# Later reciprocals of the softmax denominators, by block number, in a fused attention and feed-forward layer

## The chip, the cores and the metric

The kernel runs on the 8 cores of one Trainium2 chip. Each core takes two of the 16 sequences and runs the same program; no core waits for another. The metric is the device time of the slowest core in microseconds (us), lower is better. PE is the matrix engine, ACT the scalar engine, DVE the vector engine, POOL the GpSimd engine and SP the queue that starts most transfers.

## What is computed

One pre-norm transformer layer on x of shape (16, 2048, 1024): attention with 16 heads of width 64 under a causal mask, then a feed-forward part, each with its residual.

```python
x = x + attn(layernorm(x), w_q, w_k, w_v, w_o)
x = x + ffn(layernorm(x), rail_maker, rail_up_proj, w_cproj)

# attn: logits = q k^T / 8, causal mask, softmax over keys, times v, times w_o
# ffn:  two small block-diagonal products, exact gelu, out = h @ w_cproj.T (16384 -> 1024)
```

## The kernel before

A core handles its sequences s = 0 and 1 one after the other, and each has an attention stage and a feed-forward stage. Attention goes by pairs of heads, p = 0 to 7. A pair is computed in 40 steps (`NST`, table `STEPS`): block b of 512 queries, b = 0 to 3, meets key tile kt of 128 keys, kt = 0 to 4b+3. The last four key tiles of a block are its diagonal: they are narrower (512, 384, 256 and 128 queries), and their probabilities are masked. Counted by t from 0, block 0 is t = 0 to 3, block 1 is t = 4 to 11 (its diagonal t = 8 to 11), block 2 is t = 12 to 23 (diagonal 20 to 23), block 3 is t = 24 to 39 (diagonal 36 to 39).

For one step the engines do this. PE computes scores into `psS` (line 493). ACT takes the exponential into one of four tiles `pt` (line 703). On a diagonal tile DVE multiplies a 128x256 part of `pt` by a mask (`mask`, line 916), and PE waits for that (`p_mask`). PE multiplies with the values into `psA` (`values`, line 523), two steps behind the scores; the first tile of a block is three steps behind. The other heads' columns of `vs` are ones, so that `psA` holds numerators and denominators together.

Between these, PE works off a list of fillers planned by step (`PLAN`): the K, Q and V projections of the next pair and small sums (lines 432, 438, 443). K is evicted by ACT (line 681), Q and V by DVE (lines 868, 873, 874). POOL squares each K and Q tile (line 1015). In pair 6 there are fewer fillers, and in pair 7 they are V and the output projection (line 466).

When a block ends, at step e, this follows. At step e+2 DVE copies the numerators out of `psA` into `nt` (`num_out`, lines 923 and 924) and ACT the denominators into `dt` (`den_out`, lines 713 and 714); both free `psA`, and PE waits for both before the next block's first values. The reciprocal of the 128x512 denominators is four instructions of 128 columns (`den_reciprocal`, line 929), one per step, at e+3 to e+6. After the fourth, POOL multiplies `nt` by `dt` into `avt`, in bf16 (`product`, line 1031). `nt` and `dt` have two buffers each, so that the copies of block n wait for the product of block n-2 (`avt_ev`). `avt` is read by the output projection in pair 7 and behind it.

Every engine runs its instructions in the order in which its function issues them. On DVE a step issues, in this order: the mask of the step before, evictions of projection units that ended in this step, `num_out`, the reciprocals. On POOL a step issues squares and weight loads first, then a transfer of feed-forward weights at t = 6 and 26 (sequence 0 only), then the product.

Of the kernel before, what the change touches and what calls it, by code (L numbers as in the profile page):

```python
# [15 lines left out]
NPAIR = 8  # L16
# [3 lines left out]
STEPS = [(b, kt) for b in range(4) for kt in range(4 * b + 4)]  # L20
# [54 lines left out]
def plan(s):  # L75

    if s == 0:
        names = ["K0", "Q0", "V0", "K1", "Q1", "K2", "Q2", "K3", "Q3", "NK0", "NQ0", "NX0", "BC0"]
        before = whole([(nm[:-1], s, 0, int(nm[-1])) for nm in names])
    else:  # L80
        before = pair_items(s, 0)
    by_step = []
    for p in range(NPAIR - 1):
        items = pair_items(s, p + 1)
        if s == 0 and p == 0:

            items = whole([("V", 0, 0, i) for i in range(1, 4)]) + items + whole([("RL", 0, 0, i) for i in range(8)])
        total = sum(UNIT_COST[u[0]] for u, j in items)
        width = [512 - 128 * max(0, kt - 4 * b) for b, kt in STEPS]
        chunks = [[] for _ in STEPS]  # L90
        done, t, upto = 0.0, 0, width[0] / sum(width)
        for u, j in items:

            while done / total >= upto and t < NST - 1 and (j == 0 or u[0] not in ("NK", "NQ")):
                t += 1
                upto += width[t] / sum(width)
            chunks[t].append((u, j))
            done += UNIT_COST[u[0]]
        by_step += chunks
    own = [[] for _ in STEPS]  # L100
    for i in range(96):
        own[i // 8].append((("V", s, 7, 1 + i // 32), i % 32))
    for i in range(64):
        own[12 + i * 12 // 64].append((("O", s, 0, i // 8), i % 8))
        own[24 + i * 8 // 64].append((("O", s, 1, i // 8), i % 8))
    for i in range(32):
        own[32 + i * 8 // 32].append((("O", s, 2, i // 8), i % 8))

    own[35] += [(("M", s, 1, 0), j) for j in range(8)]
    own[38] += [(("E", s, 1, 0), j) for j in range(8)]  # L110
    by_step += own
    behind = [("O", s, 2, ec) for ec in range(4, 8)] + [("O", s, 3, ec) for ec in range(4)]
    behind += [("M", s, 1, 1)] + [("O", s, 3, ec) for ec in range(4, 8)] + [("E", s, 1, 1)]
    return before, by_step, whole(behind)
# [8 lines left out]
}  # L123

PLAN = [plan(0), plan(1)]


UID = {}
# [46 lines left out]
def build_program():  # L175
# [193 lines left out]
    def block_index(s, it):  # L369

        if 0 <= it < NIT and it % NST in BLOCK_END:
            return (s * NPAIR + it // NST) * 4 + BLOCK_END[it % NST]
        return None
# [450 lines left out]
    def vector(dve):  # L824
# [135 lines left out]
        for s in range(2):  # L960
            before, by_step, behind = PLAN[s]
            for u in ends(before):

                if s == 1 or u[0] not in ("Q", "V"):
                    unit(u)
            for it in range(NIT + 2):
                if it >= 1 and (it - 1) % NST in DIAG and it - 1 < NIT:
                    mask(s, it - 1)
                if it < NIT:
                    for u in ends(by_step[it]):  # L970
                        unit(u)
                bi = block_index(s, it - 2)
                if bi is not None:
                    num_out(bi)
                for r in range(4):
                    bi = block_index(s, it - 3 - r)
                    if bi is not None:
                        den_reciprocal(bi, r)
            for j, u in enumerate(ends(behind)):
                if j < 4:  # L980
                    den_reciprocal((s + 1) * NPAIR * 4 - 1, j)
                unit(u)
                if 4 <= j < 8:
                    normed((s, 1, 0), 2 * j - 8, 2)
            for u in range(NU):
                for ec in range(NCH):
                    n = (s * NU + u) * NCH + ec
                    g, tt = UNITS[u]
                    xx = xbuf[:, ec * 2048 + tt * 512:ec * 2048 + tt * 512 + 512]
                    dve.wait_ge(c_mm, n + 1)  # L990
                    dve.tensor_add(xx, xx, cbank(u * NCH + ec)).then_inc(c_add, 1)  # L991
                    if u == 0:
                        normed((s, 1, 1), ec, 1)
                    if ec == 0 and u - 1 in FF_NORMS[s]:
                        squares(FF_NORMS[s][u - 1])
                    if ec == 5 and u - 1 in FF_NORMS[s]:
                        variance(FF_NORMS[s][u - 1], lbank, l_var)
                    if u - 2 in FF_NORMS[s]:
                        normed(FF_NORMS[s][u - 2], ec, 1)


    def gpsimd(gp):
# [53 lines left out]
        for s in range(2):  # L1056
            before, by_step, behind = PLAN[s]
            for i in range(2):
                vv = vs[i].ap().rearrange("p (t c) -> p t c", c=256)
                gp.memset(vv[:, :, 64:192], 1.0).then_inc(ones_set, 1)  # L1060
            if s == 0:
                first_products(0)
                first_products(1)
            for u in ends(before):
                if s == 0 and (u[0], u[3]) == ("Q", 0):
                    first_products(2)
                if s == 0 and (u[0], u[3]) == ("K", 1):
                    first_products(3)
                unit(u)
            if s == 0:  # L1070
                gp.dma_start(mkb[:], mkT).then_inc(mkup_in, 16)
                gp.dma_start(upb[:], upT).then_inc(mkup_in, 16)
            for it in range(NIT):
                p, t = divmod(it, NST)
                for u in ends(by_step[it]):
                    unit(u)
                if s == 0 and t in (6, 26):
                    i = 2 * p + (t == 26)
                    if i >= 4:
                        gp.wait_ge(wcp_st[i % 4], 16 * (i // 4))  # L1080
                    gp.dma_start(wcpb[i], wcp[i]).then_inc(wcp_st[i % 4], 16)
                if s == 0 and p == 0 and t == 16:
                    gp.dma_start(wob, wo).then_inc(wob_st, 16)
                bi = block_index(s, it - 6)
                if bi is not None:
                    product(s, bi)
            product(s, (s + 1) * NPAIR * 4 - 1)
            if s == 0:
                for u in range(NU):
                    if u in FF_NORMS[s] and FF_NORMS[s][u][1] == 0:  # L1090
                        staged_casts(FF_NORMS[s][u])
                gp.wait_ge(r_mm, 2 * NU)
                for kind in ("K", "Q", "V"):
                    w_load(kind, NPAIR)
                gp.wait_ge(c_mm, NU * NCH)
# [145 lines left out]
```

## Time and profile before

| | |
|---|---|
| time, median of 2 runs | 3045.51 us (3017.64 and 3073.38) |
| the profiled execution: time, span of its slowest core | 3022.78 us, 3021.2 us |
| spans of its eight cores | 3007.6 to 3021.2 us |
| PE busy, share of the span | 2944.2 us, 97% |
| DVE busy | 1463.5 us, 48% |
| ACT busy | 1413.8 us, 47% |
| POOL busy | 287.0 us, 10% |
| chain that ended last, by engine | PE 92%, DVE 3%, issue 2%, ACT 2%, DMA 1% |

The attention stages run from about 77 to 560 us and from about 1600 to 2045 us of the span; the rest is almost all feed-forward work, in which DVE has no reciprocals and POOL no products. A row of a timeline gives the start, the time that the merged instructions took, the engine, the line and the tiles (out<-in), the number of merged instructions, and in brackets the idle time ahead and who ended it. Some matmul records can be missing from a trace.

### The profile page before, as it was taken

The page shows a single profiled execution, that of the slowest core. Times are in us where ns is not written, and L with a number is a line of the kernel's source. Part 1 is how long each engine was busy: PE and PEld are TensorE (multiplying, and loading weights), DVE is VectorE, ACT ScalarE, POOL GpSimd, SP SyncE. Part 2 cuts the span into 40 slices and gives each one's busy share as a digit, 9 for nine tenths or more (in the row PEclk, how much of TensorE's full clock was granted, in tenths as well). Part 3 has the DMA queues.
Part 4 walks back from the last instruction along what each step waited for, and adds up shares of the span by engine and source line. Part 5 has one row for each costly group of instructions (what it writes and reads, how often), then busy time and mean ns, then how long its engine had stood idle before and what let it go on. Part 6 is the DMA issues. An engine that isn't in the chain of part 4 may idle for free.

```text
span 3021.2 us, 44318 instructions; the slowest of 8 cores (3007.6 to 3021.2 us)
## 1 busy us (share of the span) xinstructions
PE 2944.2 (97%) x16000; PEld 1260.0 (42%) x16000; DVE 1463.5 (48%) x2412; ACT 1413.8 (47%) x1947; POOL 287.0 (10%) x307
## 2 busy tenths in 40 slices
PE   7899999999999999999999999999999999999999
PEld 3434434344444444444443444343444444444444
DVE  5465565674454533333336565557633333333333
ACT  4699998542233322222229999974322222222221
POOL 3233231000001000000022223200000000000000
PEclk9999999999999999999999999999999999999999
DMA  4956667103223101100170110011010001001003
GB/s 130 116 88 102 92 95 126 57 1 101 81 67 113 59 29 43 42 29 29 48 224 12 18 15 15 8 43 56 29 56 29 29 32 53 28 29 56 28 29 112
DMA packets 41556, 177.29 MB, mean 59 GB/s; under 512 B 4418, under 2 KB 4548, under 8 KB 35396
## 3 DMA queue, kind: packets, MB, share of 16 engines
q1 hardware_dynamic: 32788, 124.90, 12.1%
q0 software_dynamic: 8560, 49.55, 11.6%
q8 instruction: 138, 2.26, 0.3%
q14 instruction: 70, 0.57, 0.1%
HBM read 206.16 MB, written 53.48 MB: 86 GB/s over the span
## 4 chain that ended last, share of the span: by engine, by line
PE 92%; DVE 3%; issue 2%; ACT 2%; DMA 1%; POOL 0%; SPq 0%; DVEq 0%; POOLq 0%; ACTq 0%
PE psA L639 39%; PE psF L639 19%; PE psA L523 8%; PE psF L432 8%; PE psS L493 6%; PE psF L438 4%; PE psF L466 3%; PE psS L545 3%; DMA stg<-xt 1%; PE psS L572 1%; PE psF L560 1%; DVE nt L924 1%; ACT pt L703 1%; DVE nt L923 0%; PE psF L443 0%
## 5 line engine op out<-in xcount | busy, mean ns | idle before, releaser
L639 PE MATMUL psA<-hT,wff 128*128 128x512 bf16 x5472 | 1253.7, 380 | 0.0
L721 ACT ACTIVATE hT<-psS 128x2048 bf16<-128x2048 f32 x256 | 480.5, 1877 | 1266.3 <-PE psS L545 1266.2
L991 DVE TENSOR_TENSOR xbuf<-xbuf,psA 128x512 f32<-128x512 f32 x684 | 470.0, 687 | 721.4 <-PE psA L639 721.4
L639 PEld LDWEIGHTS psA<-hT,wff 128*128 128x128 bf16 x5472 | 521.9, 98 | 644.8 <-issue 39.6
L703 ACT ACTIVATE pt<-psS,bias 128x512 bf16<-128x512 f32 (+3 forms) x1280 | 709.5, 629 | 113.6 <-PE psS L493 104.4
L639 PE MATMUL psF<-hT,wff 128*128 128x512 bf16 x2720 | 643.4, 379 | 0.0
L991 DVE TENSOR_TENSOR xbuf<-xbuf,psF 128x512 f32<-128x512 f32 x340 | 233.7, 687 | 355.8 <-PE psF L639 355.8
L639 PEld LDWEIGHTS psF<-hT,wff 128*128 128x128 bf16 x2720 | 259.2, 98 | 320.2 <-issue 19.0
L523 PE MATMUL psA<-pt,vs 128*128 128x512 bf16 (+3 forms) x1280 | 331.2, 349 | 27.9 <-DVE pt L916 13.1
L929 DVE RECIPROCAL dt<-dt 128x128 f32<-128x128 f32 x256 | 231.6, 930 | 6.2 <-ACT dt L714 5.2
L493 PE MATMUL psS<-qs,ks 64*128 64x512 bf16 (+3 forms) x1280 | 230.5, 356 | 2.6 <-ACT pt L703 2.3
L523 PEld LDWEIGHTS psA<-pt,vs 128*128 128x128 bf16 x1280 | 112.2, 98 | 134.2 <-issue 44.8
L916 DVE TENSOR_TENSOR pt<-pt,mask 128x256 bf16<-128x256 bf16 x256 | 87.3, 345 | 154.6 <-ACT pt L703 152.3
L438 PE MATMUL psF<-wv,ln 128*128 128x128 bf16 x2048 | 158.4, 222 | 0.0
L493 PEld LDWEIGHTS psS<-qs,ks 64*128 64x128 bf16 x1280 | 61.9, 93 | 228.4 <-issue 220.1
L432 PE MATMUL psF<-ln,wk 128*128 128x512 bf16 x512 | 145.6, 387 | 5.2 <-DVE ln L952 3.7
L432 PE MATMUL psF<-ln,wq 128*128 128x512 bf16 x512 | 150.1, 383 | 0.0
L438 PEld LDWEIGHTS psF<-wv,ln 128*128 128x128 bf16 x2048 | 117.0, 98 | 48.8 <-issue 44.6
L466 PE MATMUL psF<-avt,wot 128*128 128x512 bf16 x512 | 122.3, 380 | 9.7 <-ACT rs L668 3.4
L1031 POOL TENSOR_TENSOR avt<-nt,dt 128x512 bf16<-128x512 f32 x64 | 81.2, 1269 | 322.1 <-DVE dt L929 322.0
L545 PE MATMUL psS<-ln,rails 32*128 32x512 bf16 x1024 | 101.0, 384 | 1.0 <-ACT hT L721 1.0
L1015 POOL TENSOR_TENSOR sqk<-ks 128x512 bf16<-128x512 bf16 x64 | 66.5, 1038 | 206.1 <-ACT ks L681 206.1
(82 smaller groups left out, 1188.6 us busy)
## 6 DMA issues: line engine op xcount, KB each, us to landing
wff<-wcpb SPq DMA_DIRECT2D x32, 2048.0 KB, 7.9
wcpb<-wcp POOLq DMA_DIRECT2D x16, 2048.0 KB, 19.8
xbuf<-xt SPq DMA_DIRECT2D x16, 1024.0 KB, 14.0
stg<-xt SPq DMA_DIRECT2D x64, 256.0 KB, 4.2
y<-xbuf SPq DMA_DIRECT2D x64, 256.0 KB, 2.4
wk<-wqkv POOLq DMA_DIRECT2D x16, 256.0 KB, 4.3
wq<-wqkv POOLq DMA_DIRECT2D x16, 256.0 KB, 5.6
wv<-wqkv POOLq DMA_DIRECT2D x16, 256.0 KB, 4.0
```

Of the source, the lines that this page charges most:

```text
L432: mm = pe.matmul(ps, w[:, 128 * j:128 * j + 128], lnt[s][:, j * 2048 + i * 512:j * 2048 + i * 512 + 512], start=(j == 0), stop=end)
L438: mm = pe.matmul(ps[:, 128 * tt:128 * tt + 128], lnt[s][:, tok:tok + 128], wv[:, 128 * c:128 * c + 128], start=(c == 0), stop=(c == 7))
L466: mm = pe.matmul(ps, wot[1 - slot(s, 7)][:, 1024 * j + 128 * i:1024 * j + 128 * i + 128], avt[s][:, j * 2048 + p * 512:j * 2048 + p * 512 ...
L493: mm = pe.matmul(psS[:, (T % 2) * 1024 + 512 * hh + 512 - w:(T % 2) * 1024 + 512 * hh + 512], ks[sl][64 * hh:64 * hh + 64, 128 * kt:128 * ...
L523: mm = pe.matmul(psA[:, 512 * hh + 512 - w:512 * hh + 512], vs[sl][:, 256 * kt + 128 * hh:256 * kt + 128 * hh + 128], pt[T % 4][:, 512 * h ...
L545: mm = pe.matmul(psS[:, 512 * t:512 * t + 512], rails[32 * t:32 * t + 32, 128 * G:128 * G + 128], ln2[s][32 * t:32 * t + 32, c * 2048 + tt ...
L639: mm = pe.matmul(cbank(u * NCH + ec), wff_of(s, g)[:, 1024 * ec + 128 * f:1024 * ec + 128 * f + 128], hT[u % 2][:, 512 * f:512 * f + 512], ...
L703: ex = act.activation(pt[T % 4][:, 512 * hh + 512 - w:512 * hh + 512], psS[:, (T % 2) * 1024 + 512 * hh + 512 - w:(T % 2) * 1024 + 512 * h ...
L721: act.activation(hT[u % 2][:, 2048 * h:2048 * h + 2048], psS[:], AF.Gelu).then_inc(gelu, 1)
L916: dve.tensor_tensor(pv, pv, mask2.ap().rearrange("p (h q) -> p h q", h=2), ALU.mult).then_inc(p_mask, 1)
L929: dve.reciprocal(dt_[bi % 2][:, 128 * r:128 * r + 128], dt_[bi % 2][:, 128 * r:128 * r + 128]).then_inc(d_rc, 1)
L991: dve.tensor_add(xx, xx, cbank(u * NCH + ec)).then_inc(c_add, 1)
```

## The change

The first reciprocal of a block starts 9, 5, 3 or 5 steps behind its end for blocks 0, 1, 2 and 3, where it was 3 for all; the three others follow step by step as before, and the product goes with the fourth. In pair 7, and for block 3 of pair 6, it stays at 3. So in pairs 0 to 6 block 0's reciprocals go from t = 6..9 to t = 12..15 and its product from 9 to 15; block 1's from t = 14..17 to 16..19 and its product from 17 to 19; block 2's stay at t = 26..29; and block 3's go from t = 2..5 of the next pair to t = 4..7, and its product from 5 to 7 (pairs 0 to 5). The number of instructions, their shapes and their waits are as before.

```diff
+def after_block(p, b):
+    if p == NPAIR - 1 or (p == NPAIR - 2 and b == 3):
+        return 3
+    return (9, 5, 3, 5)[b]
...
+RECIPS = {}
+PRODUCTS = {}
+for _p in range(NPAIR):
+    for _b in range(4):
+        _end = _p * NST + max(i for i, (b, kt) in enumerate(STEPS) if b == _b)
+        for _r in range(4):
+            RECIPS.setdefault(_end + after_block(_p, _b) + _r, []).append((_p, _b, _r))
+        PRODUCTS.setdefault(_end + after_block(_p, _b) + 3, []).append((_p, _b))
...
-                for r in range(4):
-                    bi = block_index(s, it - 3 - r)
-                    if bi is not None:
-                        den_reciprocal(bi, r)
+                for p, b, r in RECIPS.get(it, []):
+                    if (p, b) != (7, 3):
+                        den_reciprocal((s * NPAIR + p) * 4 + b, r)
...
-                bi = block_index(s, it - 6)
-                if bi is not None:
-                    product(s, bi)
+                for p2, b2 in PRODUCTS.get(it, []):
+                    if (p2, b2) != (7, 3):
+                        product(s, (s * NPAIR + p2) * 4 + b2)
```

DVE at the start of a pair (pair 1 of sequence 0; every pair up to 5 has the same kinds of rows), before: from the mask of t = 1 to the first mask of block 1's diagonal. `dt1` is block 3 of the pair before, `dt0` block 0 of this one.

```order
L916 TENSOR_TENSOR pt1_77<-pt1_77,mask2_99 128x2x128
L929 RECIPROCAL dt1_81<-dt1_81 128x128
L916 TENSOR_TENSOR pt2_78<-pt2_78,mask2_99 128x2x128
L929 RECIPROCAL dt1_81<-dt1_81 128x128
L916 TENSOR_TENSOR pt3_79<-pt3_79,mask2_99 128x2x128
L929 RECIPROCAL dt1_81<-dt1_81 128x128
L923 COPY nt0_82<-psA 64x512
L924 COPY nt0_82<-psA 64x512
L929 RECIPROCAL dt1_81<-dt1_81 128x128
L868 CAST qs0_66<-psF 128x512
L929 RECIPROCAL dt0_80<-dt0_80 128x128 x3
L916 TENSOR_TENSOR pt0_76<-pt0_76,mask2_99 128x2x128
```

The same stretch of the changed kernel:

```order
L935 TENSOR_TENSOR pt1_77<-pt1_77,mask2_99 128x2x128
L935 TENSOR_TENSOR pt2_78<-pt2_78,mask2_99 128x2x128
L935 TENSOR_TENSOR pt3_79<-pt3_79,mask2_99 128x2x128
L948 RECIPROCAL dt1_81<-dt1_81 128x128
L942 COPY nt0_82<-psA 64x512
L943 COPY nt0_82<-psA 64x512
L948 RECIPROCAL dt1_81<-dt1_81 128x128
L887 CAST qs0_66<-psF 128x512
L948 RECIPROCAL dt1_81<-dt1_81 128x128 x2
L935 TENSOR_TENSOR pt0_76<-pt0_76,mask2_99 128x2x128
```

Block 3's reciprocals left the masks of t = 1 to 3 and stand where block 0's stood; block 0's are gone from this stretch.

DVE at the end of block 1 of the same pair, before, from the mask of t = 11 on:

```order
L916 TENSOR_TENSOR pt3_79<-pt3_79,mask2_99 128x2x128
L868 CAST qs0_66<-psF 128x512
L923 COPY nt1_83<-psA 64x512
L924 COPY nt1_83<-psA 64x512
L929 RECIPROCAL dt1_81<-dt1_81 128x128 x3
L868 CAST qs0_66<-psF 128x512
L929 RECIPROCAL dt1_81<-dt1_81 128x128
```

and in the changed kernel:

```order
L935 TENSOR_TENSOR pt3_79<-pt3_79,mask2_99 128x2x128
L887 CAST qs0_66<-psF 128x512
L948 RECIPROCAL dt0_80<-dt0_80 128x128
L942 COPY nt1_83<-psA 64x512
L943 COPY nt1_83<-psA 64x512
L948 RECIPROCAL dt0_80<-dt0_80 128x128 x3
L948 RECIPROCAL dt1_81<-dt1_81 128x128
L887 CAST qs0_66<-psF 128x512
L948 RECIPROCAL dt1_81<-dt1_81 128x128 x3
```

A reciprocal of block 0 now stands ahead of the copies that free `psA` for block 2, and three more between them and block 1's own.

POOL from the first square of the pair's fillers to the third, before:

```order
L1015 TENSOR_TENSOR sqk_89<-ks0_68 128x512
L1031 TENSOR_TENSOR avt_0_46<-nt1_83,dt1_81 128x512
L1015 TENSOR_TENSOR sqq_90<-qs0_66 128x512
L1081 DMA wcpb<-wcp 64x16384
L1015 TENSOR_TENSOR sqk_89<-ks0_68 128x512
L1031 TENSOR_TENSOR avt_0_46<-nt0_82,dt0_80 128x512
```

and in the changed kernel:

```order
L1033 TENSOR_TENSOR sqk_89<-ks0_68 128x512
L1033 TENSOR_TENSOR sqq_90<-qs0_66 128x512
L1099 DMA wcpb<-wcp 64x16384
L1049 TENSOR_TENSOR avt_0_46<-nt1_83,dt1_81 128x512
L1033 TENSOR_TENSOR sqk_89<-ks0_68 128x512
```

Block 3's product moved behind the first Q square and stands just ahead of the second K square; block 0's product left this stretch for t = 15.

## Rows read from the trace of the kernel before

**Rows 1.** Busy us of PE, PEld, DVE, ACT, POOL: pair 1; pair 6.

```profile
156.50:211.50 55.00, 53.54 (x367) 22.75 (x367) 32.63 (x61) 50.74 (x95) 15.97 (x17) 1.00 0.62 92
431.20:483.00 51.80, 49.22 (x297) 18.52 (x298) 30.13 (x55) 49.57 (x95) 14.31 (x14) 1.00 0.56 87
```

**Rows 2.** Waits, whole span: who waited for whom, us, times, longest.

```profile
PE psA L523 <- DVE pt L916: 13.1, 17, 1.3
PE psA L523 <- DVE nt L924: 7.3, 11, 0.7
```

**Rows 3.** Groups by line: busy us, mean ns, idle before.

```profile
L929 DVE RECIPROCAL dt<-dt 128x128 f32<-128x128 f32 x256 | 231.6, 930 | 6.2 <-ACT dt L714 5.2
```

**Rows 4.** Timeline, the wait at the start of pair 2.

```profile
210.31 0.69 DVE L924 COPY nt<-psA 64x512 f32<-64x512 f32 x1
211.04 0.29 DVE L916 TENSOR_TENSOR pt<-pt,mask 128x256 bf16<-128x256 bf16 x1
211.50 0.92 PE L523 MATMUL psA<-pt,vs 128*128 128x512 bf16 x4 [0.72 <-DVE pt L916]
```

**Rows 5.** Timeline, masks that overlap a POOL instruction.

```profile
212.69 1.03 POOL L1015 TENSOR_TENSOR sqk<-ks 128x512 bf16<-128x512 bf16 x1 [6.10 <-ACT ks L681]
213.18 0.70 DVE L916 TENSOR_TENSOR pt<-pt,mask 128x256 bf16<-128x256 bf16 x1
...
221.86 1.28 POOL L1031 TENSOR_TENSOR avt<-nt,dt 128x512 bf16<-128x512 f32 x1
222.45 1.04 DVE L916 TENSOR_TENSOR pt<-pt,mask 128x256 bf16<-128x256 bf16 x2 [0.44 <-ACT pt L703]
```

**Rows 6.** Timeline, the first two diagonal tiles of block 1, pair 2.

```profile
216.62 3.58 ACT L703 ACTIVATE pt<-psS,bias 128x512 bf16<-128x512 f32 x6
218.09 2.56 DVE L929 RECIPROCAL dt<-dt 128x128 f32<-128x128 f32 x3
220.57 0.23 DVE L916 TENSOR_TENSOR pt<-pt,mask 128x256 bf16<-128x256 bf16 x1
220.81 1.04 POOL L1015 TENSOR_TENSOR sqk<-ks 128x512 bf16<-128x512 bf16 x1 [0.40 <-ACT ks L681]
221.47 0.59 PE L523 MATMUL psA<-pt,vs 128*128 128x512 bf16 x2
221.72 0.29 DVE L916 TENSOR_TENSOR pt<-pt,mask 128x256 bf16<-128x256 bf16 x1
222.38 0.49 PE L523 MATMUL psA<-pt,vs 128*128 128x384 bf16 x2
```

**Rows 7.** Timeline, the end of block 1, pair 2.

```profile
225.53 0.68 DVE L923 COPY nt<-psA 64x512 f32<-64x512 f32 x1 [1.00 <-PE psA L523]
227.56 1.03 PE L523 MATMUL psA<-pt,vs 128*128 128x512 bf16 x4
```

**Rows 8.** Timeline, diagonal of block 2, pair 2.

```profile
236.40 0.59 POOL L1005 DMA_DIRECT2D wk<-wqkv  x1
237.86 0.29 DVE L916 TENSOR_TENSOR pt<-pt,mask 128x256 bf16<-128x256 bf16 x1 [0.95 <-ACT pt L703]
239.08 0.49 PE L523 MATMUL psA<-pt,vs 128*128 128x384 bf16 x2
```

**Rows 9.** Timeline of pair 6, first diagonal tile of blocks 1 and 2.

```profile
438.93 1.05 POOL L1015 TENSOR_TENSOR sqq<-qs 128x512 bf16<-128x512 bf16 x1
440.36 0.29 DVE L916 TENSOR_TENSOR pt<-pt,mask 128x256 bf16<-128x256 bf16 x1 [0.21 <-ACT pt L703]
441.07 0.59 PE L523 MATMUL psA<-pt,vs 128*128 128x512 bf16 x2
...
454.72 1.04 POOL L1015 TENSOR_TENSOR sqk<-ks 128x512 bf16<-128x512 bf16 x1 [1.82 <-ACT ks L681]
455.85 0.29 DVE L916 TENSOR_TENSOR pt<-pt,mask 128x256 bf16<-128x256 bf16 x1 [4.41 <-ACT pt L703]
456.61 0.59 PE L523 MATMUL psA<-pt,vs 128*128 128x512 bf16 x2
```

## The prediction, made before the changed kernel ran

> **What bounds the kernel now.** I read the chain that ended last first (92% PE), then the busy time by stretch, then the waits, and last the timeline of single pairs. Only the attention stages hold anything that the change moves. There one pair (its window is taken from the fourth step on) takes 55.0 us, of which PE is busy 53.54 and ACT 50.74; pair 6, with fewer fillers, takes 51.80 us with 49.22 and 49.57 [rows 1]. DVE is busy 32.63 us of 55 and POOL 15.97. So PE sets the pace, ACT is close behind it (ahead of it in pair 6), and what DVE or POOL do costs time only where PE stands before a value product, line 523, and waits for them.
>
> The waits view names all of that: 13.1 us in 17 waits for a mask and 7.3 us in 11 for the numerator copies [rows 2], 20.4 us in the whole span, 0.7% of it. That is a first bound on any gain: 2% of the time is 60 us.
>
> The timeline shows what makes these waits. At the start of pair 2 the numerator copy of block 3 ends at 211.00, the mask of t = 1 follows at once at 211.04, ends at 211.33, and PE starts at 211.50 after 0.72 us of idleness [rows 4]. The mask is late because the copies stand ahead of it; the reciprocals stand behind it, before the change as after. The hand-over from a mask's end to PE is 211.50 - 211.33 = 0.17 us; I use it below. No wait of PE in this pair has a reciprocal just ahead of it on DVE.
>
> **The change, part by part.**
>
> *Work.* Nothing is added: 256 reciprocals of 0.93 us, 231.6 us [rows 3], 64 products and 256 masks before and after. At 32.63 us of 55 DVE has room for them in any place: nothing.
>
> *Block 3's reciprocals leave the masks of t = 2 and 3.* They covered no wait of PE: that of [rows 4] comes before the first of them. Gain: 0. Their two last now stand where two of block 0's three stood [rows 6]: three took 2.56 us from 218.09, so two end at about 219.84, and the mask behind them is free earlier than before.
>
> *Block 0's four leave block 1's diagonal, with their product.* Of this product the trace shows a price, but a covered one. A mask alone takes 0.29 us. The mask that began at 213.18 while POOL squared until 213.72 ended at 213.88, and two masks that began at 222.45 under the product of 221.86 to 223.14 took 1.04 us together, not 0.58 [rows 5]. So a mask stands until POOL's instruction is over and ends 0.16 us behind it. PE's values for these two tiles did not wait, so that the gain is again 0. Where block 0's product goes, t = 15, there is no mask.
>
> The Trainium skill has this as a rule (SBUF — State Buffer, section "Who interferes with whom"): a DVE instruction with two SBUF inputs contends with a GpSimd instruction that reads SBUF, for its whole length, and whoever issues first makes the other wait. The trace agrees [rows 5]. By this rule alone the moved products should be looked at for the masks that they now meet, and where the mask is first, nothing is lost. That speaks against this change, and it is worked out here from rows:
>
> *Block 3's product moves from t = 5 to t = 7, up to block 1's first diagonal masks.* Pairs 1 to 5 of both sequences, 10 times: the last reciprocal ends at about 219.84, the product of 1.28 us runs from about 219.90 to 221.18. The exponentials of t = 8 end at 216.62 + 3.58 = 220.20, so the mask of t = 8 comes under it, ends at 221.18 + 0.16 = 221.34, and PE can start at 221.51, where it started at 221.47: 0.04 us. The K square, which ran at 220.81, now runs behind the product, 221.18 to 222.22, and the mask of t = 9, ready at 221.72, ends at 222.38. PE could start at 222.55 and did start at 222.38 [rows 6]: 0.17 us. Together 10 x 0.2 = 2 us.
>
> *The same in pair 6, twice.* Its Q square ends at 438.93 + 1.05 = 439.98; the product follows to 441.26, the mask of t = 8 (begun at 440.36 before) ends at 441.42, PE at 441.59 in place of 441.07 [rows 9]: 0.52 us.
>
> *Block 1's product moves from t = 17 to t = 19, behind the K square and the load of `wk`.* In pairs 0 to 5 it runs from 236.40 + 0.59 = 236.99 to 238.27; the mask of t = 21 (237.86) ends at 238.43, PE is there at 239.08 [rows 8]: 0.5 us of room, 0. Pair 6 has no load of `wk`: the product starts right behind the K square at 455.76, the mask that began at 455.85 ends at 455.76 + 1.28 + 0.16 = 457.20, PE at 457.37 in place of 456.61 [rows 9]: 0.76 us. It hangs on 0.09 us who is first. Both terms of pair 6: 2 x (0.52 + 0.76) = 2.6 us.
>
> *One reciprocal of block 0 ahead of block 1's numerator copies.* DVE was idle 1.00 us before the copy at 225.53, and the reciprocal takes 0.93 to 0.95: it fits. Behind it the copies (0.68 + 0.69) end at 226.90, PE needs them at 227.56 - 0.17 = 227.39 [rows 7], so 0.49 us of lateness is free as well. 0. The seven others come behind the copies; 7 x 0.93 us and a Q eviction later it is about 234, before block 2's diagonal masks (the second of them at 237.86 [rows 8]).
>
> *Buffers.* `dt` and `nt` come free with the product. The latest is block 0's, at t = 15, needed for block 2's copies at t = 25; block 1's at t = 19 is needed at t = 41, block 3's at t = 7 for block 1's copies at t = 13. Six steps at least, of some 1.4 us each. 0. SP's and POOL's transfers of weights are passed by at most one product, 1.28 us. 0.
>
> Sum: 2 + 2.6 = about +4.6 us on the profiled 3022.78, of which pair 6 may take back a part, since ACT is busy 49.57 us of its 51.80 [rows 1]; I take +4. Both ends: 0, if every mask is first, and, if each moved product and the square behind it fell in full on PE, 24 x (1.28 + 1.04) = 56 us. By [rows 5 to 9] the truth is near the low end. The profiled 3022.78 lies 0.75% below the median of the two runs shown, 3045.51, and near the lower, 3017.64. From the middle of 3017.64 and 3022.78, 3020.2, I come to 3024 us.
>
> **The rivals.**
>
> *Nothing at all.* Masks come first or the lateness stays in the room: +0, 3020 us. For it: the estimates are 0.04 to 0.8 us a time and hang on tenths. Against: pair 6's 0.52 us does not hang on so little.
>
> *Faster.* A mask that no longer meets a reciprocal or product frees PE. For it: the waits for masks are the largest that PE has in this stage. If all of [rows 2] went, 20.4 us, 3000 us; if only the wait of [rows 4] at the starts of the 12 pairs concerned, 12 x 0.72 = 9 us, 3011 us. Against: the mask of rows 4 is behind the copies, and these wait for PE. It decides whether the reciprocal is ahead of the late mask; there it is not.
>
> *Slower by the reciprocal ahead of block 1's copies.* Place: t = 12, 14 times (pairs 0 to 6). If DVE's idle time there is taken already, the whole 0.95 us is late, less the 0.49 of room: 0.46 x 14 = 6 us more, 3030; with no room 13 us, 3037. It decides from 0.49 us of lateness on. Against: 1.00 us of idleness ahead of it.
>
> *Slower by POOL's lock in earnest.* The masks behind a late mask pile up, and POOL's own squares wait for masks in turn, which delays the sums of the fillers. Half of the 56 us: 28 us, 3048.
>
> **How the numbers follow.** The forecast (+1 to +8 us) 0.5, nothing 0.23, faster by waits of PE 0.12, the reciprocal ahead of the copies 0.08, the lock in earnest 0.07. None of these reaches 2%, about what a measurement of this kernel can tell from no change; for what I don't see I leave 0.02 faster and 0.03 slower, 0.95 within. The two runs shown differ by 1.8%, more than any term here, and the range must hold that: from 3008 (faster rival beside the lower run) to 3056 (the median shown, + 4, and a little). The likeliest case's own range, beside the profiled execution, is 3018 to 3031.
>
> **What would show it.** In pair 2 of the changed kernel: masks of t = 8 and 9 that take over 0.5 us beside a product on POOL, and a wait of PE of 0.1 to 0.3 us ahead of the values with 384 columns; in pair 6 two waits of 0.5 to 0.8. The waits of [rows 4], of 0.7 to 0.8 us, stand as before. No wait of PE for the copies at the end of block 1. The sum of PE's waits for masks grows from 13.1 us to about 18. A pair of 55.0 us becomes 55.2. Wrong: if PE's waits for masks fall, or if a pair becomes shorter than 54.9 us.

## The result

The changed kernel takes 3032.31 us (median of 11 runs), the kernel before 3022.86 us (median of 10). The ratio is 1.0032, with a 95% interval of 1.0022 to 1.0043: a small loss of about 9.7 us, clear of noise and far inside 2%. The ratio leaves out the executions in which the cores of a die ran at a lower granted clock, which the medians include, so that its 9.7 us differ a little from the 9.45 us between these. The two medians include the runs shown ahead of the prediction.

### The profile page after: what moved, and what is told of

It reads as the page before. It is cut to its first block, busy times and chain, and to the rows that moved or that the text cites. A ratio compares the mean times of both kernels' runs of the same rounds, so it can differ in the third digit from the quotient of the medians.

```text
span 3027.9 us, 44012 instructions; the slowest of 8 cores (3020.6 to 3027.9 us)
## 1 busy us (share of the span) xinstructions
PE 2919.9 (96%) x15694; PEld 1257.9 (42%) x16000; DVE 1492.5 (49%) x2412; ACT 1413.9 (47%) x1947; POOL 286.6 (9%) x307
## 4 chain that ended last, share of the span: by engine, by line
PE 88%; DVE 4%; ACT 3%; issue 3%; DMA 1%; POOL 0%; DVEq 0%; SPq 0%; POOLq 0%; ACTq 0%
PE psA L658 38%; PE psF L658 19%; PE psA L542 7%; PE psF L451 6%; PE psS L512 5%; PE psF L457 4%; PE psF L485 3%; PE psS L564 3%; ACT pt L722 2%; DVE pt L935 1%; DMA stg<-xt 1%; PE psS L591 1%; PE psF L579 1%; DVE nt L943 1%; DVE nt L942 0%
## 5 line engine op out<-in xcount | busy, mean ns | idle before, releaser
L658 PE MATMUL psF<-hT,wff 128*128 128x512 bf16 x2659 | 636.5, 379 | 4.7 <-issue 2.2
L542 PE MATMUL psA<-pt,vs 128*128 128x512 bf16 (+3 forms) x1219 | 317.7, 346 | 38.2 <-DVE pt L935 17.3
L948 DVE RECIPROCAL dt<-dt 128x128 f32<-128x128 f32 x256 | 228.1, 925 | 2.2 <-ACT dt L733 0.9
L935 DVE TENSOR_TENSOR pt<-pt,mask 128x256 bf16<-128x256 bf16 x256 | 114.6, 454 | 149.7 <-ACT pt L722 148.3
L451 PE MATMUL psF<-ln,wk 128*128 128x512 bf16 x480 | 138.7, 387 | 8.5 <-DVE ln L971 3.7
L1049 POOL TENSOR_TENSOR avt<-nt,dt 128x512 bf16<-128x512 f32 x64 | 81.1, 1267 | 284.6 <-DVE dt L948 283.6
```

What stands on the lines that cost most here:

```text
L451: mm = pe.matmul(ps, w[:, 128 * j:128 * j + 128], lnt[s][:, j * 2048 + i * 512:j * 2048 + i * 512 + 512], start=(j == 0), stop=end)
L542: mm = pe.matmul(psA[:, 512 * hh + 512 - w:512 * hh + 512], vs[sl][:, 256 * kt + 128 * hh:256 * kt + 128 * hh + 128], pt[T % 4][:, 512 * h ...
L658: mm = pe.matmul(cbank(u * NCH + ec), wff_of(s, g)[:, 1024 * ec + 128 * f:1024 * ec + 128 * f + 128], hT[u % 2][:, 512 * f:512 * f + 512], ...
L935: dve.tensor_tensor(pv, pv, mask2.ap().rearrange("p (h q) -> p h q", h=2), ALU.mult).then_inc(p_mask, 1)
L948: dve.reciprocal(dt_[bi % 2][:, 128 * r:128 * r + 128], dt_[bi % 2][:, 128 * r:128 * r + 128]).then_inc(d_rc, 1)
```

## The profile after

The page of the changed kernel, its busy times and the four groups that the change touches (lines 542, 948, 935 and 1049 are lines 523, 929, 916 and 1031 of before), busy us, mean ns and the idle time ahead of them:

```profile
PE 2919.9 (96%) x15694; PEld 1257.9 (42%) x16000; DVE 1492.5 (49%) x2412; ACT 1413.9 (47%) x1947; POOL 286.6 (9%) x307
...
L542 PE MATMUL psA<-pt,vs 128*128 128x512 bf16 (+3 forms) x1219 | 317.7, 346 | 38.2 <-DVE pt L935 17.3
...
L948 DVE RECIPROCAL dt<-dt 128x128 f32<-128x128 f32 x256 | 228.1, 925 | 2.2 <-ACT dt L733 0.9
L935 DVE TENSOR_TENSOR pt<-pt,mask 128x256 bf16<-128x256 bf16 x256 | 114.6, 454 | 149.7 <-ACT pt L722 148.3
...
L1049 POOL TENSOR_TENSOR avt<-nt,dt 128x512 bf16<-128x512 f32 x64 | 81.1, 1267 | 284.6 <-DVE dt L948 283.6
```

The masks' row on the page of the kernel before:

```profile
L916 DVE TENSOR_TENSOR pt<-pt,mask 128x256 bf16<-128x256 bf16 x256 | 87.3, 345 | 154.6 <-ACT pt L703 152.3
```

Reciprocals (228.1 us after 231.6 [rows 3]) and products (81.1 after 81.2) cost about what they did. The 256 masks went from 345 to 454 ns each, 27 us more in sum, though their number, shape and data are the same. PE has 306 matmul records fewer, which are missing records and no work saved: line 542 shows 1219 of its 1280.

The waits of the changed kernel, us, times, longest, answer to [rows 2]:

```profile
PE psA L542 <- DVE pt L935: 17.3, 29, 1.3
PE psA L542 <- DVE nt L943: 9.7, 11, 0.9
```

The first grew from 13.1 us in 17 waits to 17.3 in 29. The second only seems to have grown: it has 11 waits as before, and in each the first of four matmuls has no record ("x3" in place of "x4"), so that the wait is drawn 0.22 us too long; on core 6 of the same execution, where these records are there, it is 7.3 us in 11 again.

Waits alone don't add up to 9.7 us, so I laid the two timelines side by side: the start of each of the 640 pairs of score matmuls (line 493, now 512), of before and after. Outside pair 0 of sequence 0, whose length differs from core to core by up to 7 us, the distance between the kernels grows at three steps of a pair and hardly anywhere else. By the starts of the scores it is 0.14 us at t = 11, 0.13 us at t = 12 (in ten pairs, 1 to 5 of both sequences) and 0.42 us at t = 23 (0.66 in pair 6). Pair 6 also has 0.18 us at t = 11. Those scores stand right behind the values of t = 8, 9 and 20.

That gives a measure finer than the total time. Below, "pairs" is the time from the scores of t = 4 of pair 1 to those of t = 0 of pair 7 in sequence 0, plus that from t = 0 of pair 0 to t = 0 of pair 7 in sequence 1, the lowest of the eight cores for each. It was 321.33 + 381.14 = 702.5 us before and is 325.59 + 385.60 = 711.2 us now: +8.7 us of the 9.7.

The first two places, pair 2 (starts in this execution are 0.58 us later than in the rows of before), from the timelines of DVE, POOL and PE:

```profile
218.67 1.75 DVE L948 RECIPROCAL dt<-dt 128x128 f32<-128x128 f32 x2
220.63 1.27 POOL L1049 TENSOR_TENSOR avt<-nt,dt 128x512 bf16<-128x512 f32 x1
220.88 1.17 DVE L935 TENSOR_TENSOR pt<-pt,mask 128x256 bf16<-128x256 bf16 x1 [0.45 <-ACT pt L722]
221.87 1.08 POOL L1033 TENSOR_TENSOR sqk<-ks 128x512 bf16<-128x512 bf16 x1
222.20 0.59 PE L542 MATMUL psA<-pt,vs 128*128 128x512 bf16 x2
222.31 1.02 DVE L935 TENSOR_TENSOR pt<-pt,mask 128x256 bf16<-128x256 bf16 x2 [0.26 <-ACT pt L722]
223.24 0.48 PE L542 MATMUL psA<-pt,vs 128*128 128x384 bf16 x2
```

This answers to [rows 6]. Less 0.58 us the two reciprocals end at 219.84, as predicted. The mask of t = 8 waits for block 3's product and ends at 222.05, 0.15 us behind it; PE starts at 222.20, that is 221.62 on the old scale in place of 221.47. The mask of t = 9 waits for the square.

The third place, the diagonal of block 2 in the same pair, answers to [rows 8]:

```profile
236.27 1.04 POOL L1033 TENSOR_TENSOR sqk<-ks 128x512 bf16<-128x512 bf16 x1 [2.05 <-ACT ks L700]
237.25 0.59 POOL L1023 DMA_DIRECT2D wk<-wqkv  x1
237.48 2.03 DVE L935 TENSOR_TENSOR pt<-pt,mask 128x256 bf16<-128x256 bf16 x2 [2.39 <-ACT pt L722]
237.87 1.28 POOL L1049 TENSOR_TENSOR avt<-nt,dt 128x512 bf16<-128x512 f32 x1
239.45 0.59 PE L542 MATMUL psA<-pt,vs 128*128 128x512 bf16 x2 [0.27 <-DVE pt L935]
```

The mask of t = 20 begins 0.39 us ahead of the product and still ends behind it: PE, which waits for that mask, starts at 239.45, 0.30 us after the product's end at 239.15. This is the surprise of the case. Before the change the mask of t = 20 began in the same way, 0.2 us into the issue of the `wk` load (236.40 [rows 8]), and took 0.29 us:

```profile
236.62 0.29 DVE L916 TENSOR_TENSOR pt<-pt,mask 128x256 bf16<-128x256 bf16 x1 [4.01 <-ACT pt L703]
```

## The experiments

**The theory of the lock:** only the products count; a mask that meets a POOL instruction waits for it. **The rival, DVE's order:** a late reciprocal holds up something on DVE. A kernel with only block 3 moved gave no result: block 0's reciprocals would then stand among block 3's, and POOL, which waits by one counter for all of them, could read `dt` before its last part is written. Block 3's share is taken below from a kernel that moves block 1's product away.

**Products late, reciprocals as before.**

```diff
-            RECIPS.setdefault(_end + after_block(_p, _b) + _r, []).append((_p, _b, _r))
+            RECIPS.setdefault(_end + 3 + _r, []).append((_p, _b, _r))
```

Expected:

> Reciprocals where they were before the change (3 steps behind each block), products where the change puts them. Theory of POOL's lock: the loss is the products' alone, so 1.003 of before, and the masks of t = 20 take 1.8 us as in the changed kernel. Theory of DVE's order (a late reciprocal holds up a copy, an eviction or a mask): 1.000.

Measured 1.0046 (1.0027 to 1.0064); pairs 714.7 us, +12.2. So late products alone bring a loss, with the reciprocals where they were. (That late reciprocals bring none is shown further down, with both products clear.) The loss is even larger than the change's, in sequence 0 only (330.1 us for its pairs against 325.6; in sequence 1 384.6 against 385.6). The timelines of POOL, DVE and PE, pair 2 of sequence 0, show why:

```profile
220.12 0.55 POOL L1099 DMA_DIRECT2D wcpb<-wcp  x1
220.69 1.28 POOL L1049 TENSOR_TENSOR avt<-nt,dt 128x512 bf16<-128x512 f32 x1
221.34 1.78 DVE L935 TENSOR_TENSOR pt<-pt,mask 128x256 bf16<-128x256 bf16 x1
221.91 1.05 POOL L1033 TENSOR_TENSOR sqk<-ks 128x512 bf16<-128x512 bf16 x1
223.27 0.59 PE L542 MATMUL psA<-pt,vs 128*128 128x512 bf16 x2 [0.87 <-DVE pt L935]
```

The mask began under the product and waited for the square behind it as well: it ended at 223.12, 0.16 us behind the square's end at 222.96. In sequence 1 there is no transfer of feed-forward weights at t = 6, so the product runs earlier and is over when the mask comes:

```profile
1662.55 1.26 POOL L1049 TENSOR_TENSOR avt<-nt,dt 128x512 bf16<-128x512 f32 x1
1663.74 0.23 DVE L935 TENSOR_TENSOR pt<-pt,mask 128x256 bf16<-128x256 bf16 x1
```

**Only block 1 moved.** It splits the loss by block.

```diff
-    return (9, 5, 3, 5)[b]
+    return (3, 5, 3, 3)[b]
```

> Only block 1 is moved (5 steps behind, product from t = 17 to 19); blocks 0, 2 and 3 stay at 3. Lock: each pair loses the 0.42 us at the mask of t = 20 and pair 6 about 0.6, 12 x 0.42 + 2 x 0.6 = 6.2 us, 1.0021. DVE's order: 1.000, since block 1's reciprocals stand behind all that PE waits for.

Measured 1.0019 (1.0009 to 1.0030); pairs 708.4 us, +6.0, all of it at t = 23: 0.41 to 0.44 us in pairs 0 to 5 and 0.66 in pair 6. Two thirds of the loss are block 1's product.

**Block 1's product clear of the masks, block 3's as changed.**

```diff
-        PRODUCTS.setdefault(_end + after_block(_p, _b) + 3, []).append((_p, _b))
+        PRODUCTS.setdefault(_end + (13 if _b == 1 and _p < NPAIR - 1 else after_block(_p, _b) + 3), []).append((_p, _b))
```

> The changed kernel with block 1's product at t = 24, behind the diagonal; block 3's stays at t = 7. What is left is block 3's term alone: 0.14 + 0.13 us at the masks of t = 8 and 9 in ten pairs and 0.15 in two, 3 us, 1.0010.

Measured 1.0009 (0.9999 to 1.0018); pairs 705.9 us, +3.4, as expected, though the interval just holds 1. By the starts of the scores 2.8 us of it are at t = 11 and 12, block 3's third. The other 0.6 us are at t = 28, 0.06 us a pair, where the changed kernel loses nothing: they came with the product at t = 24.

**Both products clear of the masks, reciprocals where the change puts them.**

```diff
+def product_after(p, b):
+    if p == NPAIR - 1 or (p == NPAIR - 2 and b == 3):
+        return 6
+    return (12, 13, 6, 9)[b]
...
-        PRODUCTS.setdefault(_end + after_block(_p, _b) + 3, []).append((_p, _b))
+        PRODUCTS.setdefault(_end + product_after(_p, _b), []).append((_p, _b))
```

> Reciprocals exactly where the change puts them, but block 3's product one step later, behind the second K square (t = 8, where block 0's product ran before the change), and block 1's at t = 24, behind block 2's diagonal. Lock: nothing is lost, 1.000 to 1.0005 of before; the waits of PE at t = 8, 9 and 20 are gone. DVE's order: 1.003, as the changed kernel.

Measured 0.9998 (0.9988 to 1.0008); pairs 703.3 us, +0.8. PE's waits on core 1:

```profile
PE psA L547 <- DVE pt L940: 13.0, 16, 1.3
PE psA L547 <- DVE nt L948: 7.9, 11, 0.7
```

They are nearly those of [rows 2] again. The 0.6 us more of the second row are the 0.06 us at t = 28, 11 times, that the product at t = 24 brought in the run above too. So moving the reciprocals, one of them ahead of the copies of block 1 and three behind, costs nothing that shows and wins nothing.

**What the mask waits for: product ahead of the weight load.** At t = 19 the loads are issued behind the product.

```diff
             if kind in ("K", "Q"):
                 square(u)
+
+        def load_behind(u):
+            kind, s, p, i = u
...
                 for u in ends(by_step[it]):
                     unit(u)
+                if t == 19:
+                    for p2, b2 in PRODUCTS.get(it, []):
+                        product(s, (s * NPAIR + p2) * 4 + b2)
+                for u in ends(by_step[it]):
+                    load_behind(u)
...
                 for p2, b2 in PRODUCTS.get(it, []):
-                    if (p2, b2) != (7, 3):
+                    if (p2, b2) != (7, 3) and t != 19:
                         product(s, (s * NPAIR + p2) * 4 + b2)
```

> The changed kernel, but at t = 19 POOL multiplies block 1 ahead of the load of wk and not behind it. In the changed kernel the mask of t = 20 begins 0.2 us into the issue of that load and ends 0.15 us behind the product that follows it, 1.8 us in all. Theory of the queue (a mask waits for the POOL instruction that runs and for the one that is ready behind it, and the issue of a transfer does not hold the port): here the product ends 0.6 us earlier and only it is waited for, so that the loss of 0.42 us per pair at t = 20 is gone and the ratio is 1.0032 less 0.0017, about 1.0015. Rival (the issue of a transfer holds the port like any other POOL instruction): the mask waits for both in the other order, the loss stays, 1.003.

Measured 1.0005 (0.9995 to 1.0015); pairs 706.6 us, +4.1 (the loss at t = 23 is gone in pairs 0 to 5, and stays 0.66 in pair 6, which has no such load). The timelines of POOL, DVE and PE, pair 2:

```profile
235.72 1.27 POOL L1052 TENSOR_TENSOR avt<-nt,dt 128x512 bf16<-128x512 f32 x1
235.93 1.53 DVE L935 TENSOR_TENSOR pt<-pt,mask 128x256 bf16<-128x256 bf16 x2 [2.39 <-ACT pt L722]
236.93 0.59 POOL L1023 DMA_DIRECT2D wk<-wqkv  x1
237.48 0.59 PE L542 MATMUL psA<-pt,vs 128*128 128x512 bf16 x2
```

Two masks are over at 237.46, inside the issue of the load (236.93 to 237.52); the first of them ends at 237.13, 0.15 us behind the product. So the issue of a transfer does not hold a mask up. It was the product, queued behind the issue, that did.

**Block 1's product in two halves.**

```diff
+            at = p * 2048 + b * 512
+            if b == 1 and p < NPAIR - 1:
+                gp.tensor_tensor(avt[s][:, at:at + 256], nt[bi % 2][:, 0:256],
+                                 dt_[bi % 2][:, 0:256], ALU.mult)
+                gp.tensor_tensor(avt[s][:, at + 256:at + 512], nt[bi % 2][:, 256:512],
+                                 dt_[bi % 2][:, 256:512], ALU.mult).then_inc(avt_ev, 1)
+            else:
...
```

> The changed kernel, but block 1's product is two instructions of 256 columns in pairs 0 to 6. If the port is given, at the end of each instruction, to whoever asked first, the mask of t = 20 still comes behind the first half at least, and behind both if the second half is ready and asks before it: then 0.42 us and a little more are lost per pair as in the changed kernel, 1.003. If the mask gets in between the halves, it ends about 0.6 us earlier, PE does not wait, and the ratio is about 1.0015.

Measured 1.0031 (1.0013 to 1.0049); pairs 711.6 us, +9.1; 0.56 us is lost at t = 23 in place of 0.42 in pairs 0 to 5, but 0.12 in place of 0.66 in pair 6. The timelines of POOL, DVE and PE in pair 2:

```profile
233.55 0.59 POOL L1023 DMA_DIRECT2D wk<-wqkv  x1
233.77 2.51 DVE L935 TENSOR_TENSOR pt<-pt,mask 128x256 bf16<-128x256 bf16 x3 [2.39 <-ACT pt L722]
234.16 0.74 POOL L1051 TENSOR_TENSOR avt<-nt,dt 128x256 bf16<-128x256 f32 x1
234.85 0.72 POOL L1053 TENSOR_TENSOR avt<-nt,dt 128x256 bf16<-128x256 f32 x1
235.88 0.59 PE L542 MATMUL psA<-pt,vs 128*128 128x512 bf16 x2 [0.39 <-DVE pt L935]
```

The mask of t = 20 let both halves pass (the second ends at 235.57, PE starts 0.31 us later). Pair 6 has no load of `wk` ahead of the product, and there the same mask came between the halves:

```profile
456.06 0.72 POOL L1051 TENSOR_TENSOR avt<-nt,dt 128x256 bf16<-128x256 f32 x1
456.19 0.74 DVE L935 TENSOR_TENSOR pt<-pt,mask 128x256 bf16<-128x256 bf16 x1 [2.79 <-ACT pt L722]
456.74 0.78 POOL L1053 TENSOR_TENSOR avt<-nt,dt 128x256 bf16<-128x256 f32 x1
```

It began 0.13 us behind the first half's start and ended at 456.93, 0.15 us behind its end, and the second half, which had nothing to wait for either, ended later. Both happen on all eight cores and in both sequences, 96 times the one and 16 times the other. So smaller pieces didn't help where a transfer's issue stood ahead of them, and did where none stood. (The mask's start differs as well: ahead of both halves in the one case, behind the first half's in the other. The runs don't separate the two.)

**A version that could beat both: block 2's copies ahead of the eviction of their step.** In the kernel before, PE waits 0.66 us a pair for the numerator copies of block 2, just ahead of the scores of t = 28, and what stands ahead of them on DVE is a maximum over the K squares (0.69 us), not a reciprocal. The edit goes on the kernel before.

```diff
+                bi = block_index(s, it - 2)
+                if bi is not None:
+                    num_out(bi)
                 if it < NIT:
                     for u in ends(by_step[it]):
                         unit(u)
-                bi = block_index(s, it - 2)
-                if bi is not None:
-                    num_out(bi)
```

> The kernel before, with the numerator copies issued ahead of the evictions of the same step. Only at t = 25 does this swap anything in the steady pairs: the maximum over the K squares (0.69 us and a small one) goes behind the copies of block 2. PE's waits of 0.66 us for these copies, one in each of 12 pairs, should be gone or nearly: 12 x 0.66 = 8 us, 0.997 to 0.998 of before. If something else is late there (the denominators' copies on ACT, or a bank for the next V unit), 1.000.

Measured 0.9998 (0.9989 to 1.0008), though pairs take 698.0 us, -4.5. The scores of t = 28 come 0.40 us earlier, not 0.66: in place of the copies PE now waits 0.16 us for an exponential of ACT (line 703) just ahead of them. In pair 7 an eviction of the output projection comes behind the copies, and each sequence gives 0.66 us back there. The timelines of DVE and PE in pair 7:

```profile
501.95 0.69 DVE L924 COPY nt<-psA 64x512 f32<-64x512 f32 x1
502.68 1.28 DVE L905 TENSOR_TENSOR xbuf<-xbuf,psF 128x512 f32<-128x512 f32 x2
503.51 1.46 PE L466 MATMUL psF<-avt,wot 128*128 128x512 bf16 x6 [0.60 <-DVE xbuf L905]
```

**The same for block 2 of pairs 0 to 6 only.**

```diff
+                bi = block_index(s, it - 2)
+                ahead = it % NST == 25 and it // NST < NPAIR - 1
+                if ahead:
+                    num_out(bi)
                 if it < NIT:
                     for u in ends(by_step[it]):
                         unit(u)
-                bi = block_index(s, it - 2)
-                if bi is not None:
+                if bi is not None and not ahead:
                     num_out(bi)
```

> The kernel before, with only block 2's numerator copies (t = 25, pairs 0 to 6) ahead of the eviction of their step. With the copies first in every block, the trace showed 0.40 us won at t = 28 in each of 12 pairs and 0.66 us lost at t = 16 of pair 7 in each sequence, where an output-projection eviction came behind the copies. Here the loss is left out: 12 x 0.40 = 4.8 us, 0.9984 of before. If the win is made up for elsewhere in the span, 1.000.

Measured 0.9998 (0.9980 to 1.0015); pairs 698.1 us, -4.4. The loss in pair 7 is gone, and the time still does not follow. The interval was wide, so it ran again:

> The same kernel as in the run before, on another chip or at another time, since that comparison's interval (0.9980 to 1.0015) holds both 0.9984 and 1.000. Expected 0.9984; if it is again 0.9998, the win of 4.8 us seen in the trace's attention stages does not reach the time.

Measured 1.0001 (0.9991 to 1.0011), pairs 698.1 us. The win is given back, and the starts of the scores show where: from the first scores to t = 4 of pair 1, sequence 0, the eight cores took 73.6 to 77.3 us and once 81.1 before the change, and 78.6 to 80.8 us here. Two things take it. The first is a wait that the swap makes itself. In pair 0 of sequence 0 an eviction of V ends in the step of the copies too; it now stands behind them, and PE waits for it. The rows of DVE and PE, core 0:

```profile
119.39 0.68 DVE L923 COPY nt<-psA 64x512 f32<-64x512 f32 x1 [1.17 <-PE psA L523]
120.09 0.69 DVE L924 COPY nt<-psA 64x512 f32<-64x512 f32 x1
120.82 0.42 DVE L873 CAST vs<-psF 128x256 bf16<-128x256 f32 x1
121.16 0.41 DVE L874 CAST vs<-psF 128x256 bf16<-128x256 f32 x1
121.83 0.40 PE L443 MATMUL psF<-sqq,ind 128*32 128x512 bf16 x4 [1.68 <-DVE vs L874]
```

The scores of t = 27 come 1.75 us later by it, on every core of all four runs that swap in this pair, and on no core of the others. On 11 of these 32 cores those of t = 28 come another 1.6 us later (on one, 1.0): behind the 1.68 us in which PE stood, its clock fell. On core 0 of the last run below the granted clock is 0.50 to 0.56 from 122.4 to 126.0 us of the span (0.50 is 1.2 GHz, the lower of the two levels), and the V products take 311 ns each; here on core 0 it stays at 1.00 (2.4 GHz), and they take 219. The second has no name: PE stops in the middle of a value product at the end of pair 0 with nothing that the profile shows it to wait for, 1.6 to 5.2 us on the eight cores before and 2.9 to 7.1 here. The row of core 0 before, and then that of core 0 here:

```profile
142.47 0.61 PE L523 MATMUL psA<-pt,vs 128*128 128x512 bf16 x1 [2.89 <-issue]
```

```profile
148.81 0.61 PE L523 MATMUL psA<-pt,vs 128*128 128x512 bf16 x1 [6.73 <-issue]
```

**The swap from pair 1 on.**

```diff
-                ahead = it % NST == 25 and it // NST < NPAIR - 1
+                ahead = it % NST == 25 and it // NST < NPAIR - 1 and (s == 1 or it > NST)
```

> As the run before (block 2's numerator copies ahead of the eviction of their step), but not in pair 0 of sequence 0. In the two runs with pair 0 included, all cores won 2.4 us in pairs 0 to 6 of sequence 1 and about 2 in pairs 1 to 6 of sequence 0, but took 75.1 to 81.2 us for pair 0 of sequence 0, where the kernel before takes 73.6 to 77.3 on seven of eight cores: PE stops there for 2 to 7 us with nothing that it waits for. If the swap in pair 0 lengthens that stop, it is back to 74 to 77 us here and the win of 4.4 us reaches the time, 0.9985. If the stop's length is chance, or comes from elsewhere, pair 0 takes 79 to 81 us on some or all cores again and the ratio is 1.000.

Measured 0.9973 (0.9957 to 0.9988), without the wait of 1.68 us and with pair 0 at 74.0 to 77.4 us on seven cores and 79.1 on one. It ran once more, with the kernel that swaps in pair 0 too beside it on the same chip:

> The same kernel as in the run before. There the cores took 74.0 to 77.4 us for pair 0 (one 79.1) and the ratio was 0.9973, more than the 4.4 us (0.9985) that the pairs account for, on a chip whose times were some 0.8% above the others'. Expected 0.9985; 1.000 would mean that the earlier ratio was chance.

> The kernel with the swap in pair 0 too, on the same chip as the run beside it: pair 0 of sequence 0 takes 79 to 81 us on most cores, and the ratio is 1.000 again. If it is 0.9985 as well, pair 0 is not what took the win.

Measured 0.9985 (0.9961 to 1.0009), median 3017.81 us, pair 0 at 73.7 to 78.5 us, for the one; 0.9997 (0.9988 to 1.0007), median 3022.09 us, pair 0 at 79.3 to 81.2 us, for the other; the kernel before 3023.63 us on that chip. One of the two comparisons of the better version has an interval below 1, the other just holds it, and both agree with the 4.4 us in its pairs. That the win is there rests on the pairs; in the time it is near the limit of what these runs can tell.

| kernel | ratio, interval | pairs, us against before |
|---|---|---|
| the change | 1.0032 (1.0022 to 1.0043) | +8.7 |
| products late only | 1.0046 (1.0027 to 1.0064) | +12.2 |
| block 1 only | 1.0019 (1.0009 to 1.0030) | +6.0 |
| change, block 1's product at t = 24 | 1.0009 (0.9999 to 1.0018) | +3.4 |
| change, both products clear | 0.9998 (0.9988 to 1.0008) | +0.8 |
| change, product ahead of load | 1.0005 (0.9995 to 1.0015) | +4.1 |
| change, product in halves | 1.0031 (1.0013 to 1.0049) | +9.1 |
| before, block 2's copies first from pair 0 | 0.9998 (0.9980 to 1.0015), 1.0001 (0.9991 to 1.0011), 0.9997 (0.9988 to 1.0007) | -4.4 |
| before, block 2's copies first from pair 1 | 0.9973 (0.9957 to 0.9988), 0.9985 (0.9961 to 1.0009) | -4.4 |

## Why the prediction was right or wrong

*What bounds the kernel.* Right. PE's own work sets the pace, and the change cost what PE waits for at line 542. Neither rival by DVE's order, the faster one or the reciprocal ahead of the copies, came true.

*Reciprocals.* Right: three steps put their cost at 0 (room on DVE, block 3's leaving the masks, one of block 0's ahead of the copies), and the kernel with both products clear bears them out. In the changed kernel the reciprocal ahead of block 1's copies ends at 226.24, the first copy starts at 226.38, and the last ends at 227.77, in time for PE, which starts the values at about 228.20 (that record is missing, the next is at 228.41).

*Block 0's product.* Right: block 1's later masks are faster (0.29 us at t = 11 where two took 1.04 us together), and nobody waits for them.

*Block 3's product, pairs 1 to 5.* Mechanism and places right, 2 us predicted and 10 x 0.27 = 2.7 us measured. The product began 0.21 us behind the last reciprocal and not 0.06, which moved the mask of t = 8 from 0.04 to 0.14 us; at t = 9 it was 0.13 for 0.17.

*Pair 6.* At t = 20 0.66 us measured for 0.76 predicted. At t = 8 it was 0.2 us and not 0.52. The product began right behind the Q square, as predicted, but this square began earlier than before, since block 3's product no longer stood ahead of it. Less 3.36 us, by which this execution is later there, the product began at 439.70 and not at 439.98, and PE at 441.26 and not at 441.59:

```profile
443.06 1.26 POOL L1049 TENSOR_TENSOR avt<-nt,dt 128x512 bf16<-128x512 f32 x1
443.73 0.74 DVE L935 TENSOR_TENSOR pt<-pt,mask 128x256 bf16<-128x256 bf16 x1 [1.02 <-ACT pt L722]
444.62 0.59 PE L542 MATMUL psA<-pt,vs 128*128 128x512 bf16 x2
...
459.23 1.26 POOL L1049 TENSOR_TENSOR avt<-nt,dt 128x512 bf16<-128x512 f32 x1
459.36 1.48 DVE L935 TENSOR_TENSOR pt<-pt,mask 128x256 bf16<-128x256 bf16 x2 [2.79 <-ACT pt L722]
```

The scores behind it, of t = 11, came 0.18 us later. At t = 12 sequence 1 had made all of that up, and sequence 0 0.04 us of it, which leaves 0.1 us in all: pair 6 took back a part, as I had thought it may.

*Block 1's product, pairs 0 to 5: the step that failed.* The prediction put the product behind the load of `wk`, at 236.99 to 238.27, found the mask of t = 21 under it with 0.5 us of room, and wrote 0. Times and place came true to 0.1 us (237.87, less the 0.86 us by which the pair was late, is 237.01). But it looked at the mask of t = 21 alone. The mask of t = 20, begun at 236.62 and so ahead of the product, it does not name, and "where the mask is first, nothing is lost" let it pass at 0. That mask waited for the product: 0.42 us in 11 pairs, 4.6 us, half of the whole loss. With it the working comes to 2.7 + 4.6 + 1.3 + 0.1 = 8.7 us, what the pairs show.

*The sum.* +4 us forecast, +9.7 measured; 3024 against 3032.31 us, inside the range. The sign was right, and the size was less than half because of that one term. The last 1.0 us of the 9.7 lies outside the pairs measured and is not placed. Of the signs named ahead, the sum of PE's waits for masks came true (17.3 us for about 18), while a pair grew by 0.69 us (0.14 + 0.13 + 0.42) and not by 0.2, and pair 6 has one wait of 0.5 us and not two.

*The faster rival* failed as argued: PE's waits of 0.72 and 0.80 us at the start of a pair [rows 4] are there unchanged.

*The rule* of the Trainium skill (SBUF — State Buffer, "Who interferes with whom"), that whoever issues first makes the other wait, holds where only one POOL instruction is about: 222.05 against a product's end of 221.90. At t = 20 the mask's row begins first, during the issue of a transfer, and it waits all the same for the product behind that issue, and for both halves of it in the kernel that splits it.

## What to carry to other kernels

When a two-input DVE instruction on a critical path meets POOL, look not only at the POOL instruction that runs but, where that is the issue of a transfer, at what stands ready behind it: the issue was no gap for DVE here. Move POOL's long instructions to where DVE has none of those; moving DVE's own slack work bought nothing here. And compare start times of one recurring instruction between two traces: it placed a loss of 0.3% to a tenth of a microsecond, where busy times and waits did not.

## What the hardware showed that I had not expected

A mask of 0.29 us took 1.8 us: it began during the issue of a POOL transfer (237.25 to 237.84) and had to let the ready product behind it pass (until 239.15). With nothing ready behind the issue the same mask was through in 0.29 us. With the product in two ready halves behind the issue it let both pass; with the product in front of the issue it came right behind the product.

What decides who goes first is open. A square that became ready only after the mask had begun did not pass it (ACT's K copy ended at 221.25, the mask began at 220.88, and the square took 1.08 us in place of 1.04). In the kernel with late products alone a square did pass a mask; there the square's input was complete at 221.44 and the reciprocal ahead of the mask ended at 221.42, too close to tell who asked first. All this would fit a rule by which whoever asked first goes first, with the ready instructions in POOL's queue counted as having asked. But in pair 6 of the kernel with halves the mask passed a second half that was as ready as in pairs 0 to 5, where it did not. So that rule doesn't hold as it stands, and none was shown in isolation. What the runs do show is that the order of product and transfer's issue on POOL decides over the 0.42 us.

PE stops for some microseconds at one place at the end of pair 0 with nothing that the profile names. In the four runs of kernels that swap the copies in pair 0 too the stop was longer on most cores (medians of 5.2 to 6.7 us in a run, against 3.2 before and 3.3 to 3.6 in the two that leave pair 0 out). With the wait of 1.68 us for V's eviction, and the lower clock behind it on some cores, it hid the win of 4.4 us. Why the swap lengthens it is open: the transfers of these microseconds were not varied.
